# Moving ScalarE's log-table load behind the tanh of x, and the tanh-table load behind the scale

### What is the reference?

```python
def _rmsnorm(x, w, eps=1e-06):
    return x * jax.lax.rsqrt(jnp.mean(x * x, -1, keepdims=True) + eps) * w

def _mamba2(x, Win, Wconv, bconv, dt_bias, A_log, D, gn_w, Wout):
    zxbcdt = x @ Win
    z = zxbcdt[..., :DIN]
    xBC = jax.nn.silu(_causal_conv(zxbcdt[..., DIN:DIN + CONVDIM], Wconv, bconv))
    ...
    y = _ssd(xh, dt, A, Bm, Cm) + rev(_ssd(rev(xh), rev(dt), A, rev(Bm), rev(Cm)))
    y = y + D[None, None, :, None] * xh
    y = _rmsnorm(y.reshape(b, l, DIN) * jax.nn.silu(z), gn_w)
    return y @ Wout
```

### What does the change do?

In the first two groups of each long call the log-table load moves from unit 14 of the group's count (ahead of that unit's tail) to behind the tanh of x at unit 16; the sum of squares goes from 15 to 16, Ln and Exp from 15 to 17, the output projection from 16 to 17 and the scaling from 17 to 18. The tanh-table load moves from the head of the tanh of x at unit 16 to directly behind the Exp of unit 17. The first of each group's two tanh of z goes from unit 2 to unit 3. The third group's Ln and the last group's halves stay.

```diff
@@ -375,7 +375,7 @@
         def z_due(tau, groups):
 
             m, r = divmod(tau, 8)
-            return 2 * m + (r == 4) if r in (2, 4) and 0 <= m < groups else None
+            return 2 * m + (r == 4) if r in (3, 4) and 0 <= m < groups else None
 
         def finished_by_dve(u, units):
 
@@ -979,10 +979,10 @@
                     if tau >= units:
                         sum_half(tau - units)
                         out_half(tau - units)
-                    g = every(tau, 8, 15, groups)
+                    g = every(tau, 8, 16, groups)
                     if g is not None and g < groups - 2:
                         sum_squares(g)
-                    g = every(tau, 8, 16, groups)
+                    g = every(tau, 8, 17, groups)
                     if g is not None and g < groups - 2:
                         project_out(g)
                     g = every(tau, 8, -7, groups)
@@ -1258,8 +1258,6 @@
                     k = every(tau, 4, -7, 2 * groups)
                     if k is not None and k >= 1:
                         place_x_bias(k)
-                    if tau % 8 == 0 and 16 <= tau < units:
-                        nc.scalar.preload_act_table_set(TANH_EXP)
                     k = every(tau, 4, -4, 2 * groups)
                     if k is not None and k > 0:
                         tanh_x(k)
@@ -1285,14 +1283,16 @@
                         for hd in range(2):
                             last = A(squares[g % 2][hd], Z2[:, TOK * hd + BANK * g:TOK * hd + BANK * g + BANK], ACT.Square)
                         last.then_inc(sg("gated_squared"), 1)
-                    if tau in (14, 22, units - 4) and tau <= units - 4:
+                    if tau in (16, 24, units - 4) and tau <= units - 4:
                         nc.scalar.preload_act_table_set(LN_EXP)
-                    g = every(tau, 8, 15, groups - 1, ((groups - 2, units - 2),)) if groups > 1 else None
+                    g = every(tau, 8, 17, groups - 1, ((groups - 2, units - 2),)) if groups > 1 else None
                     if g is not None:
                         act.wait_ge(sg("squares_psum"), c * (NGROUP - 1) + g + 1)
                         A(gate, bank[sum_bank(g, groups)], ACT.Ln, bias=C("eps6x4")).then_inc(sg("gate_log"), 1)
                         act.wait_ge(sg("gate_log"), c * (NGROUP - 1) + g + 1)
                         A(gate, gate, ACT.Exp, scale=-0.5).then_inc(sg("gate_scale"), 1)
+                        if g < groups - 2:
+                            nc.scalar.preload_act_table_set(TANH_EXP)
 
                     if tau in (units - 1, units + 1):
                         half = int(tau == units + 1)
@@ -1877,7 +1877,7 @@
                         if groups > 1:
                             scale_out(groups - 2)
                         scale_half(0)
-                    g = every(tau, 8, 17, groups)
+                    g = every(tau, 8, 18, groups)
                     if g is not None and g < groups - 2:
                         scale_out(g)
                     for offset, work_ in ((-4, gate_bc), (-2, scale_scores)):
```

### What does the profiler show before the change?

The page is one execution under the profiler, slowest core; times in us unless marked ns, Lnnn a source line. Parts: engine busy times, 40 slices in busy tenths (PEclk is TensorE's granted clock), DMA queues, the critical chain, the costliest instruction groups (busy, mean ns, idle before and its releaser), DMA issues.

```text
span 1136.8 us, 26766 instructions; the slowest of 8 cores (1129.9 to 1136.8 us)
## 1 busy us (share of the span) xinstructions
PE 900.7 (79%) x10692; PEld 450.2 (40%) x10692; DVE 837.9 (74%) x1306; ACT 780.1 (69%) x1347; POOL 615.8 (54%) x519
## 2 busy tenths in 40 slices
PE   2516776677765589989988998996899989889986
PEld 2312222222211245545544554553454445435443
DVE  2363999999995668667876776785787668668765
ACT  1027787777842668767966886795688669758865
POOL 0001787777885057527725762872377267337823
PEclk9997888888987889999998999998999999989999
DMA  8004544456551551034015103400340250034011
GB/s 260 0 1 50 65 59 62 66 70 75 74 75 50 157 112 34 3 96 92 7 48 106 42 3 96 92 8 28 78 89 3 67 116 12 28 78 89 2 25 29
DMA packets 115749, 69.50 MB, mean 61 GB/s; under 512 B 91032, under 2 KB 96248, under 8 KB 114600
## 3 DMA queue, kind: packets, MB, share of 16 engines
q1 hardware_dynamic: 110920, 64.26, 29.2%
q0 software_dynamic: 4704, 3.52, 1.4%
HBM read 22.85 MB, written 4.54 MB: 24 GB/s over the span
## 4 chain that ended last, share of the span: by engine, by line
PE 34%; DVE 16%; ACT 15%; POOL 15%; issue 13%; DMA 6%; SPq 1%; POOLq 0%; ACTq 0%; DVEq 0%
POOL Z L1352 10%; PE bank L814 7%; PE bank L848 6%; PE bank L900 3%; PE bank L918 3%; PE bank L828 2%; PE bank L930 2%; DMA decays_kept<-extra 2%; DMA SS<-decays_kept 2%; DVE O L1838 1%; ACT bank L1202 1%; ACT bank L1248 1%; PE bank L941 1%; ACT O L1257 1%; ACT O L1286 1%
## 5 line engine op out<-in xcount | busy, mean ns | idle before, releaser
L1622 DVE TENSOR_TENSOR_SCAN Z<-SS,bank 128x512 f32<-128x512 f32 x128 | 155.1, 1212 | 0.0
L1352 POOL TENSOR_TENSOR Z<-Z,folded_weights 128x512 f32<-128x512 f32 x96 | 127.3, 1333 | 49.8 <-DVE Z L1622 49.8
L1396 POOL TENSOR_TENSOR SQ<-SQ,folded_weights 128x512 f32<-128x512 f32 x79 | 99.7, 1271 | 84.3 <-DVE SQ L1856 83.3
L814 PE MATMUL bank<-folded_weights,work 128*64 128x128 f32 x1856 | 135.1, 292 | 3.0 <-ACT bank L1202 0.2
L1402 POOL TENSOR_TENSOR SQ<-O,SQ 128x512 f32<-128x512 f32 x86 | 112.8, 1316 | 27.9 <-ACT O L1257 26.7
L1135 ACT ACTIVATE SS<-extra,small 128x504 f32<-128x504 f32 x128 | 90.3, 714 | 51.8 <-DVE Z L1622 48.5
L814 PEld LDWEIGHTS bank<-folded_weights,work 128*64 128x64 f32 x1856 | 108.3, 145 | 36.6 <-issue 32.2
L1765 DVE SCALAR_TENSOR_TENSOR work<-SQ,bank 64x512 f32<-64x512 f32 x116 | 79.5, 685 | 43.7 <-ACT SQ L1226 42.2
L321 POOL DMA_DIRECT2D decays_kept<-extra x48 | 32.1, 674 | 145.1 <-ACT extra L1192 128.9
L900 PE MATMUL bank<-SQ,work 128*32 128x64 f32 x3712 | 108.9, 223 | 0.3
L1248 ACT ACTIVATE bank<-bank 128x512 f32<-128x512 f32 x145 | 85.0, 586 | 26.6 <-PE bank L848 25.4
(11 more groups left out here) (284 smaller groups left out, 2012.3 us busy)
## 6 DMA issues: line engine op xcount, KB each, us to landing
work<-XP SPq DMA_DIRECT2D x116, 134.0 KB, 2.5
extra<-SQ SPq DMA_DIRECT2D x32, 256.0 KB, 4.8
extra<-work SPq DMA_DIRECT2D x32, 256.0 KB, 4.9
Y<-Y SPq DMA_DIRECT2D x28, 256.0 KB, 4.3
block_weights<-callw SPq DMA_DIRECT2D x8, 735.0 KB, 4.3
decays_kept<-extra POOLq DMA_DIRECT2D x42, 64.0 KB, 3.0
work<-decays_kept SPq DMA_DIRECT2D x88, 24.0 KB
SS<-dec_rhs SPq DMA_DIRECT2D x2, 1024.0 KB, 8.7
```

The lines of the kernel that those rows point to most:

```text
L814: last = mm(bank[3][64 * b:64 * b + 64, 128 * j:128 * j + 128], XS[(k // 2) % 2][b][:, PADL * q + at:PADL * q + at + L], w, start=False, s ...
L1352: g.tensor_tensor(hc[t_ % 11], hs[t_ % 4], c_rep[k % 2][t_ % 2], ALU.mult).then_inc(sg("s1_hc"), 1)
L1396: g.tensor_tensor(MM[u % 3], MM[u % 3], Dhalf, ALU.add).then_inc(sg("mixed"), 1)
L1622: v.tensor_tensor_scan(hs[t_ % 4], decay1[t_ % 3], weighed(t_), 0.0, ALU.mult, ALU.add).then_inc(sg("s1_h"), 1)
```

### What were the times without the change?

| what | value |
|---|---|
| time, median of 2 runs | 1146.58 us (1140.9 to 1152.26) |
| the profiled execution: time, span of its slowest core | 1138.62 us, 1136.8 us |
| busy share of the span: PE, DVE, ACT, POOL | 79%, 74%, 69%, 54% |
| table loads at lines 1289 and 1262 | 22 and 14, of 1283 ns each |
| mean of one: abs L1248, exp L1253 and L1257 | 586, 574 and 600 ns |
| mean of one: tanh of x L1226, bias L1202 | 599 and 600 ns |
| mean of one: decay matmul L848 | 401 ns |

### What was expected?

TensorE was taken to set the pace mid-call, busy 33.30 of 34 us. Adding 24 us of waits, less about 7 x 0.4 and some 12 us, gave about +9 on 1146.58: 1155 us, between 1136 and 1171.

### Did it help?

Slower: a run takes 4.3% more time than it did.

The changed kernel takes 1190.25 us against 1140.85 us for the kernel before on the same chip; the ratio is 1.0428, with a 95% interval of 1.04 to 1.0457. It is slower by more than 2%, and above the range that was forecast.

The account below looks back on a forecast made before the run.

Parts of the forecast that it names:

- The direction and the place: Mid-call TensorE sets the pace; the output projection would wait for the Ln, an earlier tanh of x gain nothing; net +9 us.
- The size of that wait: TensorE at the projection: about 2 us in group 0, 1.5 us in group 1, over seven calls 24 us added.
- The step that failed first: At the output projection, only TensorE's standing time was added, 7 x 3.5 = 24 us; no term for slower matmuls.
- The second step that failed: TensorE's removed waits: about 7 x 0.4 us ahead of the sums and some 12 us of the VectorE waits taken back.
- The sum as it was: Whole-kernel total: 24 us of projection waits added, less the removed sum and VectorE waits, net about +9 us.

### Why was the prediction wrong?

**The cause.** The Ln of the gate's scale came too late: TensorE stood 30.9 us waiting for it ahead of the output projection, and ran the projection slower behind that wait. With the log load, the sum of the squares, the Ln, the Exp and the tanh load put back in their old places, and the projection, the scaling and the tanh of z left in the new ones, the kernel took 1146.67 us, 1.0044 times the kernel before; the whole change took 1190.25 us, 1.0428 times. So about nine tenths of the loss hang on these late instructions. With the Ln, its Exp and the tanh load alone one place earlier than in the change, the kernel took 1159.72 us, so moving these three alone took back 30.5 us. The sum was not moved by itself.

**The direction and the place were right.** The prediction said that TensorE sets the pace in the middle of a call, that its output projection would now stand waiting for the Ln, and that an earlier tanh of x would buy little. The trace of the change shows that wait, 30.9 us in 14 pieces of 1.95 to 2.47 us. The tanh of x did come earlier: VectorE's wait for it fell from 42.2 to 15.3 us, and the time rose all the same. But the forecast was a loss of 9 us, and it was 49.4 us, from 1140.85 to 1190.25. The forecast of 1155 us also started from 1146.58 us, the median of two executions, 5.7 us above the median of ten, which brought it nearer to the measured time by chance.

**The size of that wait** was put at 24 us, from ScalarE's 4.5 us against TensorE's 2.4 us of work since the decay matmul of unit 18, the third unit of the third group, on which all engines work while the first group's output is made. It measured 30.9. In the call of the timeline ScalarE took 4.6 us and TensorE 2.2 us, so the durations were nearly right; the waits were 2.46 us in group 0 (forecast 2) and 1.95 us in group 1 (forecast 1.5).

**The step that failed first: the clock was left out.** The sum priced the wait alone and took the matmuls behind it at their old 1.98 us, without a reason. But behind most of the waits the granted clock fell, to 0.60 over 4 us in one place, which lies between the two levels of 1.2 and 2.4 GHz and has most of that stretch at the lower one; the projection took 3.57 us there. In all its matmuls grew from 42.6 to 54.8 us on core 3. Filling the same wait with matmuls whose results nobody uses kept the clock at 1.00 there and brought the time from 1190.25 to 1176.0 us. The Trainium skill, page "TensorE: Matmul & The Clock Gate", section "HAM oscillation — how this bites in real kernels", tells of a matmul kernel whose waits for data between bursts of matmuls make the next burst start at half rate; the trace agrees, with 3.57 us against 1.98 behind a wait of 2.46 us, shorter than the waits of that kernel.

**The second step that failed: what was to be taken back.** The prediction took off some 15 us of old waits of TensorE: those ahead of the sum of the squares, and those for VectorE's absolute values near the end of a call. These did shrink, from 2.4 to 0.0 us and from 14.0 to 6.0 us. But a new wait of 7.3 us appeared, 14 times some 0.5 us, ahead of the decay matmul that followed the sum before the change: it makes the distances of a unit, and waits for VectorE's product with the scores that frees its bank. Before, the two matmuls of the sum, 1.12 us, stood ahead of that decay matmul, and it had no wait; the change put them behind it. Over all decay matmuls TensorE's idle time went from 12.3 + 7.9 + 11.9 = 32.1 us to 18.2 + 8.2 + 2.2 = 28.6 us, so with the sum's 2.4 us some 6 us came back. The prediction counted the waits that the move takes away and put at nothing the time that the moved sum had filled. The runs fit this: the new wait stands, at 3.7 to 7.4 us, in all three variants that keep the sum in its new place, and is gone where the sum went back together with the log load and the Ln.

**The sum as it was.** On core 3: 30.9 us of wait and 54.8 - 42.6 = 12.2 us of slower projection, less about 6 us, give 37 of the 47.2 us by which the span grew. The other 10 us are not traced to single rows. The delay also reaches other engines: VectorE waited 57.5 us for the projection, and not at all before. With the projection alone one unit later than in the change TensorE's wait for the Ln was 2.3 us, and yet the time was still 1168.55 us; VectorE then waited 45.2 us for the projection, and TensorE 11.4 us for GpSimd. There the projection was late by its own place as well.

**Why the Ln is late.** ScalarE stood idle for 2.54 us ahead of the exp of unit 18, since that unit's decay matmul waits for VectorE. Before, in the same call, the log load, the Ln and the Exp, 1.28 + 0.69 + 0.63 = 2.60 us, filled that hole, and 0.21 us of idle time were left. The change empties the hole and puts this work into the stretch behind it, where ScalarE has no time free. Moving the Ln one place forward there, ahead of an abs, an exp and a bias, brought the wait from 30.9 to 13.5 us and the time to 1159.72 us, although that packs ScalarE's work still closer. So it was not the crowding that cost.

**The parts that do not matter.** The first tanh of z one unit later and the tanh load directly behind the Exp, put into the kernel before, gave 1141.51 us, a ratio of 1.0024.

### What carries over to other kernels?

When work is moved on an in-order engine, look first at what it filled, on each engine that has a part in the move: here a load, a Ln and an Exp that stood where ScalarE would have waited anyway, and a sum that stood where TensorE would have. Such work costs next to nothing in its place, and moved on it does. Then compare, from one common event, how long each engine takes to the point where they meet; here that gave 24 us for a wait that measured 30.9. Where the engine that waits is TensorE, price the matmuls behind the wait at the lower clock as well. And do not credit a vanished wait until it is known what the moved instructions had covered.

### What did the runs show of the hardware?

Waits of about 2 us were followed by a lower clock in most cases: behind 9 of the 14 waits of 1.95 to 2.47 us the projection took 3.2 to 3.6 us instead of 1.98, and behind one 2.44 us. Behind the other four, three of them of 2.46 us, it took 1.98 (behind one of these the granted clock was 1.00 from 882 to 886 us), so the same stop does not always cost the same; what decides was not tested.

A table load takes 1.28 us here and nothing more: in the change the log load began at 878.09, and the abs behind it at 879.38; before, the tanh load began at 853.26, and the tanh of x that needs it at 854.55. The Trainium skill, page "ScalarE: Activation LUTs", section "What ACT_TABLE_LOAD costs", gives about 1283 ns for the load, as measured here, and a drain of about 1380 ns more for every switch of set; no run here shows that drain, and by this trace a preloaded switch costs the load alone.
